# Smaller VectorE pieces in the edge steps of a graph attention layer: the scan in eight, two scalings in four

### What does this kernel compute?

```python
h = relu(layernorm(x))                       # 100000 x 64
g = layernorm(h) * ln1_g + ln1_b
q, k, v = g @ Wq + bq, g @ Wk + bk, g @ Wv + bv   # 2 heads of 64
e = edge_attr @ We                           # 50000 x 128
alpha = sum(q[dst] * (k[src] + e)) / 8       # per edge and head
a = softmax of alpha over the edges of one dst
agg = segment_sum(a * (v[src] + e), dst)
o = agg @ Wp + bp + h
layer = gelu(layernorm(o) * ln2_g + ln2_b @ W1 + b1) @ W2 + b2 + o
out = x + layer
```

### What was edited?

Three VectorE operations of a step are cut into more instructions over the same elements: the scan from four of 256 elements to eight of 128, `z_second` and `residuals` from one of 512 elements to four of 128. The semaphore is still raised by the last piece.

```diff
             def residuals(b, par):
-                dve.tensor_tensor(HB[par][:, :, :], aug_d[par][:, :, 0:C], wide(rs[par][:, RX], C),
-                                  ALU.mult).then_inc(h_ready, 1)
+                rx = rs[par][:, RX]
+                for t in range(0, ET, 2):
+                    ins = dve.tensor_tensor(HB[par][:, t:t + 2, :], aug_d[par][:, t:t + 2, 0:C],
+                                            wide(rx[:, t:t + 2], C), ALU.mult)
+                ins.then_inc(h_ready, 1)
...
             def z_second(s, par):
-                dve.tensor_tensor(tiles(z2e[:, :]), OE[par][:, :, :], wide(rs[1 - par][:, RO], C),
-                                  ALU.mult).then_inc(z2e_ready, 1)
+                ro = rs[1 - par][:, RO]
+                for t in range(0, ET, 2):
+                    ins = dve.tensor_tensor(tiles(z2e[:, :])[:, t:t + 2, :], OE[par][:, t:t + 2, :],
+                                            wide(ro[:, t:t + 2], C), ALU.mult)
+                ins.then_inc(z2e_ready, 1)
...
-                for n in range(0, HC * ET, HC * ET // 4):
-                    q = slice(n, n + HC * ET // 4)
+                for n in range(0, HC * ET, HC * ET // 8):
+                    q = slice(n, n + HC * ET // 8)
                     ins = dve.tensor_tensor_scan(flat(running[par])[:, q], spans[:, q],
                                                  flat(weighted)[:, q], 0.0, ALU.mult, ALU.add)
                 ins.then_inc(scanned, 1)
```

### Where does the old version spend its time?

How to read it: one execution, slowest core, us unless ns; L and a number is a source line. 1 busy time by engine, 2 the same in 40 slices (tenths; PEclk the granted TensorE clock), 3 DMA queues, 4 the chain that set the end, 5 groups by cost and what they waited for, 6 DMA issues and landing times.

```text
span 1583.8 us, 26916 instructions
## 1 busy us (share of the span) xinstructions
PE 1177.5 (74%) x6932; PEld 898.7 (57%) x6932; DVE 1343.1 (85%) x4833; ACT 1108.9 (70%) x2805; POOL 1200.3 (76%) x1239
## 2 busy tenths in 40 slices
PE   1677777778788788888888888888888888882001
PEld 1344444445455677767777776776777777761000
DVE  7999999999998589999999999999999999980003
ACT  3777777777777568788787888878888888861001
POOL 7777777777777777777777777677777777777775
PEclk9999999998999779999999999999999999985555
DMA  6455555555554444455444544445433444331110
GB/s 150 107 159 158 159 159 159 159 159 159 159 143 147 109 117 127 138 163 157 138 138 142 167 150 138 148 146 167 132 117 130 149 155 130 104 125 58 44 44 18
DMA packets 101474, 210.98 MB, mean 133 GB/s; under 512 B 28594, under 2 KB 40855, under 8 KB 95211
## 3 DMA queue, kind: packets, MB, share of 16 engines
q1 hardware_dynamic: 56432, 136.41, 27.6%
q0 software_dynamic: 44976, 73.86, 17.6%
HBM read 110.55 MB, written 103.51 MB: 135 GB/s over the span
## 4 chain that ended last, share of the span: by engine, by line
POOL 74%; issue 22%; DMA 1%; DVE 1%; PE 0%; ACT 0%; POOLq 0%; SPq 0%; ACTq 0%; DVEq 0%
POOL G L496 48%; POOL out L539 24%; POOL ends L508 1%; POOL G L531 1%; DMA ends<-G 1%; DMA G<-edge_rows 0%; DMA xf<-in_x,dstg 0%; PE v_ps L800 0%; DMA srci<-in_src 0%; ACT L975 0%; DVE DX L1383 0%; DVE frec L1384 0%; POOL DX L552 0%; POOL out L563 0%; DVE hid L1412 0%
## 5 line engine op out<-in xcount | busy, mean ns | idle before, releaser
L539 POOL DMA_INDIRECT out<-G,scati x392 | 400.6, 1022 | 124.8 <-issue 118.5
L496 POOL DMA_INDIRECT G<-in_x,srci x392 | 383.7, 979 | 121.5 <-issue 119.2
L496 POOL DMA_INDIRECT G<-in_x,dstg x392 | 382.7, 976 | 119.4 <-issue 119.1
L821 ACT ACTIVATE DO<-DX,dnm 128x64 f32<-128x64 f32 x800 | 195.7, 334 | 0.0
L1080 DVE SCALAR_TENSOR_TENSOR DO<-DO,drs,bp_b 128x64 f32<-128x64 f32 x800 | 164.3, 281 | 0.0
L676 PEld LDWEIGHTS tp<-wq_s,DO 65*128 65x128 f32 x784 | 108.6, 208 | 68.3 <-ACT DO L866 44.1
L676 PE MATMUL tp<-wq_s,DO 65*128 65x128 f32 x784 | 118.7, 299 | 30.6 <-ACT DO L866 30.2
L598 PE MATMUL tp<-ident,aug_s 128*97 128x128 f32 x392 | 78.6, 332 | 63.1 <-DVE aug_s L1177 59.1
L1298 DVE TENSOR_TENSOR_SCAN rec<-factors,hid 128x256 f32<-128x256 f32 x196 | 120.1, 675 | 5.5
L598 PE MATMUL tp<-ident,z 128*128 128x128 f32 x400 | 70.3, 309 | 62.5 <-DVE z L1113 62.5
L598 PEld LDWEIGHTS tp<-ident,z 128*128 128x128 f32 x400 | 53.1, 157 | 104.4 <-DVE z L1113 57.6
(11 more groups left out here) (279 smaller groups left out, 3160.9 us busy)
## 6 DMA issues: line engine op xcount, KB each, us to landing
states<-rec SPq DMA_DIRECT2D x49, 528.0 KB
X<-ends SPq DMA_DIRECT2D x49, 512.0 KB
DX<-in_x SPq DMA_DIRECT2D x48, 512.0 KB, 6.8
ends<-G POOLq DMA_DIRECT2D x24, 1024.0 KB
out<-OUTS SPq DMA_DIRECT2D x96, 256.0 KB
XD<-ends SPq DMA_DIRECT2D x49, 256.0 KB
edge_rows<-OUTE SPq DMA_DIRECT2D x49, 256.0 KB, 2.7
G<-edge_rows POOLq DMA_DIRECT2D x24, 512.0 KB, 3.9
```

What stands on the lines that cost most here:

```text
L496: pool.indirect_dma_start(G[:, b % GR * XT + t, :], None, x, bass.IndirectOffsetOnAxis(ap=table[:, j:j + 1], axis=0))\
L539: pool.indirect_dma_start(out, bass.IndirectOffsetOnAxis(ap=scati[:, j:j + 1], axis=0), G[:, g * XT + t, :], None, bounds_check=last_row, ...
L821: ins = act.activation(DO[d % DR][:, t, :], DX[d % DR][:, t, :], ACT.Relu, bias=dnm[d % 2][:, t:t + 1])
```

### How fast was the old version?

| what | value |
|---|---|
| time, median | 1586.69 us |
| profiled execution, time and span | 1585.53 us, 1583.8 us |
| busy: DVE / POOL / PE / ACT | 1343.1 / 1200.3 / 1177.5 / 1108.9 us |
| chain that ended last, by engine | POOL 74%, issue 22%, DMA 1%, DVE 1% |
| chain that ended last, by line | gathers L496 48%, scatters L539 24% |
| most frequent length of a gather / of a scatter in the timeline, and idle before the next | 0.94 / 0.97 us, 0.30 us |
| scan, 128x256, x196 | 675 ns each, four in 2.44 us |
| z2e and HB, 128x512, x49 each | 687 and 685 ns |
| statistics of 128 elements (L1148), eight in a row | 274 ns each, eight in 1.64 us |

### What happened to the run time?

New time over old: 0.9836, so faster.

The changed kernel takes 1559.93 us (median of four runs, 1558.02 to 1562.53) against 1586.2 us (now four runs): ratio 0.9836, 95% interval 0.9817 to 0.9855, that is 26 us less. The direction was forecast; the time lies 2 us under the range.

A forecast was written before the change was run, and what follows sets the result against it. GpSimd's back-to-back gathers and scatters were taken to set the end. From 1586.2 us, 8 us saved at the scan and 8 us at z2e and HB, together 16 us, gave 1571 us, range 1562 to 1579.

The forecast's parts named there:

- What sets the end: GpSimd's gathers and scatters follow each other throughout; the chain that ended last is 96% its work and issue time.
- slack of some 100 us: VectorE's last row store at 1439.9 us, last fetch at 1558.4 us; its step grows 0.65 us, 32 us in 49 steps.
- Release at each piece's end: In GpSimd's indirect DMAs, one access waits for the end of the VectorE piece then running, and of that piece only.
- The strongest rival: Access gets in only behind all eight scan pieces: hits wait 1.4 us instead of 0.31, about 1625 us; chance of slower 0.05.
- the access 0.1 us into each DMA: In each gather or scatter, the GpSimd access that waits on VectorE comes about 0.1 us after the DMA begins.
- The excess before: Edge steps, 600 to 1450 us: 344 gathers carry 0.05 us extra, 316 scatters 0.06 us: 17 + 19 = 36 us.
- what the shorter pieces keep: Scan keeps 0.39 of 0.59 us a step, z2e and HB about 0.07 of 0.18 each: 8 us saved at each part.
- 0.59 and 0.37 us a step: Waits by exposure before the change: 0.59 us a step at the scan, 0.37 us at z2e and HB together.

### Why was the prediction right in its way and too small in size?

**The main cause, as measured.** GpSimd's gathers and scatters run back to back from start to end. Each behaves as if it had one access that waits while VectorE runs a piece of the scan, of z2e (the second normalised rows) or of HB (the scaled residual rows), all with two inputs in SBUF, and that goes on when that piece ends. Shorter pieces shorten the wait. The waits at the three operations fell from 34.4 to 5.2 us, GpSimd's indirect DMAs from 1167.0 to 1141.3 us, and the time from 1586.2 to 1559.9 us. With the scan in eight pieces alone the kernel was 10.3 us faster, with z2e and HB in four alone 14.2 us; with the change kept but the scan in two pieces of 512 elements, it was some 23 us slower than with eight of 128. In the traces of all six kernels the span is the summed length of the gathers and scatters plus 416 to 418 us.

**What sets the end: right.** The forecast said that GpSimd does, and that VectorE may lose 32 us inside a slack of some 100 us. VectorE's step grew by 0.70 us, its last row store moved from 1439.9 to 1471.3 us, and the last fetch of such rows was still only at 1533.4 us. With four further instructions of 280 ns put into each of VectorE's steps of the kernel before, the time did not rise (ratio 0.9987, 0.9977 to 0.9998), and most of the gain did not come: it isn't the longer step that made the kernel faster.

**Release at each piece's end: right.** The strongest rival, that the access gets in only behind the whole run of eight (about 1625 us), didn't occur: the longest wait at the scan was 0.47 us with pieces of 256, 0.18 us with 128, and 0.97 us with 512. The forecast also put the access 0.1 us into each DMA. That isn't shown: in the kernel before, a DMA that began 0.02 us ahead of a later piece of the scan wasn't held, and one that began 0.003 us behind the start of such a piece was held for 0.47 us.

**The excess before: nearly right in all, wrong in its parts.** It was put at 36 us and was 34.4 us, but as 22 us at the scan and 14 us at z2e and HB, where the trace has 15.4 and 19.0 us. By chance alone z2e and HB would meet a DMA about equally often; HB did in 38 steps and z2e in 25. A scatter or gather that z2e holds puts the second one after it 0.13 us into HB. With the four instructions added, one of them between z2e and HB, HB was met in 20 steps, and its waits were 5.6 instead of 12.0 us.

**The step that failed: what the shorter pieces keep.** The forecast took an access at any moment of a piece to wait for the rest of it, half a piece on average, so that the scan would keep two thirds of its waits and the other two 0.07 of 0.18 us a step each: 16 us saved. In place of 20 us only 5.2 us stayed. Two things were missed. First, a DMA that begins near a piece's end isn't held. Pieces of 256 follow each other every 0.583 us, and the longest wait was 0.47 us, for a DMA that began with the piece; one that began over 0.48 us into it waited under 0.03 us. With 128 elements the period is 0.316 us and the longest wait 0.18 us. Over a piece the mean wait is then 0.47 x 0.47 / (2 x 0.583) = 0.19 us against 0.18 x 0.18 / (2 x 0.316) = 0.05 us: halving a piece leaves about a quarter, not half. The forecast's own terms pointed there: its 0.59 and 0.37 us a step make 47 us in 49 steps, its rows only 36 us, and it scaled the one down to the other without asking why. Second, a held DMA sets the next one at a fixed distance from the end of a piece. With eight pieces only 1 of 19 DMAs that began in the scan right after a held one was held too, while the kernel before had 13 of 39. By chance alone the mean of 0.05 us would leave 0.05 x (2.63 / 1.27) x 49 = 5 us at the scan, and the trace has 2.5 us. Had the forecast kept 5 of 36 us, it would have been 31 us down; with what came back elsewhere (some 4 us), about 1560 us.

**Two inputs in SBUF.** In six traces 284 gathers and scatters began 0.05 to 0.5 us into an operation of 128x512 elements and 0.69 us that reads one input from PSUM; none waited more than 0.03 us, where z2e and HB, as long but with both inputs in SBUF, held one for up to 0.52 us. The Trainium skill (SBUF — State Buffer, § Who interferes with whom) states that a VectorE instruction with two inputs in SBUF contends with a GpSimd instruction that reads SBUF. The traces fit: the scan, z2e and HB have two such inputs, and the four statistics of 128 elements with one, added to each step of the kernel before, held no DMA by more than 0.03 us. The same section reports a probe in which `tensor_tensor` didn't stall a DMA that GpSimd issues, and infers why. For indirect DMAs the measurement decides against that: z2e and HB are such operations. Which access of GpSimd waits isn't shown.

### What carries over to other kernels?

Where GpSimd's indirect DMAs set the end and VectorE has time to spare, cut VectorE's long operations with two SBUF inputs into pieces. The wait falls faster than the length of the piece, and VectorE's extra time (0.70 us a step here) costs nothing until its own slack is gone. Look for it in the lengths of the DMAs, not in the idle time: the profile shows the wait as busy time of GpSimd. When the two engines' cycles meet at fixed distances, count the hits from the trace instead of taking them by chance. Here the same operation in the node blocks (line 1113, still whole, 8.1 us of waits) is the next one to try; no run here did.

### What was not expected of the hardware?

- A VectorE piece holds a DMA for less than its own time: pieces of the scan that follow each other every 0.583, 0.316 and 1.142 us held one for at most 0.47, 0.18 and 0.97 us, and DMAs that began in the last 0.07 us of a piece weren't held. Which part of the piece is free can't be told, as the trace doesn't show where in the DMA the access lies.
- A held DMA fixes where the next ones begin. With the scan in two pieces, none of the 38 DMAs that began in it right after a held one was held, while a hold at z2e brought the second next DMA into HB (both were held in 19 steps of the kernel before, in 2 when HB came 0.2 us later).
- The exact meeting of the two engines may be worth some us: four instructions that added 0.82 us to VectorE's step made the kernel no slower, but 2.0 us faster (ratio 0.9987, 0.9977 to 0.9998), with 6.7 us less of waits in the profiled execution, the fastest of ten.
